# Weights of M as two row arrays, bulk loads behind the transposes, one sum moved ahead in the last unit of a masked attention layer

## The chip, the cores and the metric

One Trainium2 chip, all eight cores. Each core runs the same program on 512 of the 4,096 nodes and exchanges nothing with the others. The metric is the device time of the slowest core in microseconds. The engines of a core are TensorE (PE, with its weight loads as PEld), VectorE (DVE), ScalarE (ACT), GpSimd (POOL) and SyncE (SP), which issues every DMA of this kernel; 16 DMA engines carry them.

## What is computed

A pre-norm graph attention layer with a dense mask:

```python
h = jnp.maximum(_layernorm(x, axis=-1), 0.0)      # x: 4096 x 512
q = h @ W_q.T + b_q
k = h @ W_k.T + b_k
v = h @ W_v.T + b_v
z = scale * (q @ k.T)                             # 4096 x 4096
spare_z = z * adj_tensor
spare_z = jnp.where(spare_z == 0.0, -10000.0, spare_z)
out = jax.nn.relu(jax.nn.softmax(spare_z, axis=1) @ v)
return x + out
```

## The kernel before

**Algebra.** q and k are never formed. With M = W_q' W_k (contracted over the 512 output rows of both) a score is h M h', plus a term per query and a constant from the biases (terms that are the same for a whole row fall away only where nothing is masked, so they are kept: u, q_bias, b_term). A core makes M, then g = M' h for its own 512 rows, then scores against all 4,096 rows, and weighs h itself with the softmax weights p; W_v comes in at the very end. Numbers that TensorE multiplies stand as pairs of f16, high and low, and each product is three matmuls (HI_LO).

**Tiles.** h_all holds 32 tiles of 128 rows, first as x in f32, then in place as the pair. A quad is four tiles (one load_x of 1 MB; quad 0 in two halves, load_first_x). A group is eight tiles; unit n = 4*group + c stands for a group of keys and a block c of 128 queries, 16 units in all. Per unit: score(n, 0) and score(n, 1) on TensorE (12 matmuls each, the two halves of the group), evacuate of both on DVE (adds q_bias, multiplies by the adjacency, load_adj(n), 512 KB), mask, maximum and bias (find_bias) on DVE, exp and high_p on ACT, low_p on DVE, turn_p on SP (a transposing DMA from p_pair to pT), weigh(n) on TensorE (24 matmuls), add_o(n) on DVE, which fades and adds the sums o. TensorE does weigh(n-2) between the scores of unit n and n+1.

**Preparing h.** Per tile: row_stats on DVE, moments per quad, roots (quad 0 on DVE, others on POOL), rectify and high_h on ACT, low_h on DVE (from tile 16 on POOL), then turn_h(t) on SP: a transposing DMA of tiles t and t+1 from h_all into h_turned. A quad takes two of them; score(n, half) and g wait for the semaphore of their quad.

**Weights.** w_rows is a host array of 128 x 4 x 1026: W_k, W_q, b_q and b_k side by side, partition p holding rows 4p to 4p+3. W_PARTS loads row set e = 0 (in two pieces, load_first_w), e = 1, and e = 2, 3 together. It lies in the second half of h_turned, so turn_h(8), the first into that half, waits until M's products are done. M is 16 f32 products (product_m), four per e, with edge_row between; its norm (squares_of on ACT, totals through a matmul, then `norm_sq` and the scale `up` on DVE) is needed before high_m and low_m.

**Order.** Everything is written out by hand: each engine's list is in program order, and semaphores tie them. SP's list is one queue: a DMA is issued only when all before it are, and a turn_h or turn_p that waits for its data holds all behind it.

Of the kernel before, what the change touches and what calls it, by code (L numbers as in the profile page):

```python
# [5 lines left out]
F32 = mybir.dt.float32  # L6
# [20 lines left out]
UNITS = GROUPS * QT  # L27
# [17 lines left out]
H_TURNED = 4 * KC * HALF  # L45
# [1 line left out]
WARM_UPS = 10  # L47
POOL_ROOT_OPS = 12
G_COLS = ROWS // 2
W_COLS = 2 * DIM + 2  # L50
W_PARTS = (slice(0, 1), slice(1, 2), slice(2, KC))
HI_LO = ((0, 0), (1, 0), (0, 1))
HI, LO = 0, 1
# [9 lines left out]
WV_AT = 12  # L63


def adj_preln_attention(nc, x, adj_t, w_rows, wv_t, bv, out):
    ctx = ExitStack()
    with ctx:
        def sb(name, shape, dt):
# [10 lines left out]
        h_turned = sb("h_turned", [P, 2 * H_TURNED + 4 * KC], F16)  # L80
# [56 lines left out]
        h_pair = h_all[:, :, :].rearrange("p t n -> p (t n)").bitcast(F16).rearrange("p (t s n) -> p t s n", n=DIM, s=2)  # L137
        hT = h_turned[:, 0:2 * H_TURNED].rearrange("p (b h t s k n) -> p b h t s k n", b=2, h=2, t=QUAD, s=2, k=KC)

        w_all = h_turned[:, H_TURNED:H_TURNED + 2 * KC * W_COLS].bitcast(F32).rearrange("p (k n) -> p k n", k=KC)  # L140
        wk_all, wq_all = w_all[:, :, 0:DIM], w_all[:, :, DIM:2 * DIM]
        b_cols = [w_all[:, :, 2 * DIM + j] for j in range(2)]
        m_pair = o_sum[:, :, :].rearrange("p t n -> p (t n)").bitcast(F16).rearrange("p (s k n) -> p s k n", s=2, k=KC)
        edge_space = p_pair[1][:, :, :].rearrange("p s n -> p (s n)").bitcast(F32)
        w_row, u_part = edge_space[:, 0:DIM], edge_space[:, DIM:2 * DIM]
# [120 lines left out]
        def w_part(e):  # L266
            return min(e, 2)

        def w_sum(e):

            return 32 if e == 0 else 16

        def tile_runs(bank):
            return bank.rearrange("p (t n) -> p t n", n=P)
# [4 lines left out]
        def _(sp):  # L279
# [2 lines left out]

            def load_w(i):
                es = W_PARTS[i]
                sp.dma_start(w_all[:, es, :], w_rows[:, es, :]).then_inc(w_loaded[i], 16)

            def load_first_w():
                for cols in (slice(0, DIM), slice(DIM, W_COLS)):
                    sp.dma_start(w_all[:, 0, cols], w_rows[:, 0, cols]).then_inc(w_loaded[0], 16)

            def load_first_x(i):
                ts = slice(2 * i, 2 * i + 2)
# [2 lines left out]
            def load_x(g):  # L295
                sp.dma_start(h_all[:, QUAD * g:QUAD * g + QUAD, :], x_quads[g]).then_inc(x_loaded[g], 16)

            def load_adj(n):
                if n >= ADJ_BUFS:
                    sp.wait_ge(evacuated, score_at(n - ADJ_BUFS, 1) + 1)  # L300
                sp.dma_start(adj_buf[n % ADJ_BUFS][:, :], adj_t[n]).then_inc(adj_loaded[n % ADJ_BUFS], 16)
# [26 lines left out]
                                       p_pair[n % 2][:, :, :].rearrange("p s n -> p (s n)")  # L328
                                       ).then_inc(p_moved[n % 2], 16)

            load_first_w()
            load_w(1)
            load_first_x(0)
            load_first_x(1)
            load_w(2)
            load_x(1)
            load_adj(0)
            load_x(2)
            turn_h(0)
            turn_h(2)  # L340
            load_x(3)
            load_adj(1)
            load_x(4)
            turn_h(4)
            turn_h(6)
            load_adj(2)
            load_x(5)
            load_x(6)
            load_x(7)
            load_adj(3)  # L350
            turn_p(0)
            load_adj(4)
            turn_p(1)
            load_adj(5)
            turn_h(8)
            turn_h(10)
            turn_p(2)
            turn_h(12)
            turn_h(14)
            for n in range(QT, UNITS):  # L360
                turn_p(n - 1)
                if n + 2 < UNITS:
                    load_adj(n + 2)
# [370 lines left out]
        def _(dve):  # L734
# [270 lines left out]
            for n in range(QT, UNITS):  # L1005
                evacuate(n, 0)
                if n == QT:

                    for b in (4, 5):
                        for t in ROOTS[b]:  # L1010
                            row_stats(t)
                        moments(b)
                evacuate(n, 1)
                find_bias(n)
                add_o(n - 3)
                for t in STATS_IN.get(n, ()):
                    row_stats(t)
                if n in ROOTS_IN:
                    moments(ROOTS_IN[n])
                if n >= QT + 1:  # L1020
                    add_sum(n - 1)
                if n == WV_AT - 1:
                    dve.wait_ge(wv_squared, KC)
                    v.tensor_reduce(wv_square_sum[:, :], wv_squares[:, :], AX_X, ALU.add).then_inc(wv_square_sum_ready, 1)
                if n == WV_AT:
                    scale_wv()
                if n == WV_AT + 1:
                    for k in range(KC):
                        low_wv(k)
                low_p(n)  # L1030
# [54 lines left out]
```

## Time and profile before

| | before |
|---|---|
| device time, three runs | 233.13, 233.88, 234.43 us |
| median | 233.88 us |
| profiled execution, time | 233.43 us |
| its span, slowest core (core 5) | 231.6 us |
| spans of the eight cores | 227.0 to 231.6 us |
| PE busy | 219.3 us, 95% |
| DVE, ACT, POOL busy | 157.1, 106.2, 48.3 us |
| moved by DMA | 39.26 MB |

The span runs from the first to the last instruction of a core. A time in a chain or a timeline is counted from the start of that core's span. "PEclk" is TensorE's clock as the throttle granted it: 1.00 is 2.4 GHz, 0.50 is 1.2 GHz. SPq is SP's own queue: the time in which it issues a DMA; the DMA lands later.

### The profile page before, as it was taken

Reading aid. Unit: us, or ns where it says so; the run is one execution under the profiler, and the core shown is the slowest. Engines: PE = TensorE matmul, PEld = TensorE weight load, DVE = VectorE, ACT = ScalarE, POOL = GpSimd, SP = SyncE. Lnnn points to the kernel's source line nnn. Section 1 sums busy time; section 2 is a strip of 40 time slices with the busy share of each in tenths; the row PEclk is TensorE's granted clock in tenths of the full one; section 3 lists DMA queues with packets and bytes.
Section 4 is the critical chain, followed back from the end, with each engine's and each line's share of the span. In section 5 each row is a group of like instructions: output and inputs, shape, how many; then the busy total and the mean of one; then the engine's idle time right before and its main releaser. Section 6 shows DMA issues by size and latency. Waiting matters only on the chain.

```text
span 231.6 us, 3068 instructions; the slowest of 8 cores (227.0 to 231.6 us)
## 1 busy us (share of the span) xinstructions
PE 219.3 (95%) x1038; PEld 107.0 (46%) x1038; DVE 157.1 (68%) x338; ACT 106.2 (46%) x182; POOL 48.3 (21%) x115
## 2 busy tenths in 40 slices
PE   8999799989959999999999999999999999799993
PEld 7323374744424444444444444444444444345672
DVE  0289846969989598689885864636485964653533
ACT  2439639258749305849353719264452404231000
POOL 1000030050080017927733084130000000000000
PEclk9999979999988999999999999999999999999999
DMA  4899985779999994199987998949177075331211
GB/s 118 237 378 282 181 248 192 147 176 325 279 204 269 208 183 118 37 238 159 281 193 141 241 238 184 227 90 200 22 161 171 10 120 184 61 65 28 91 43 47
DMA packets 72287, 39.26 MB, mean 169 GB/s; under 512 B 67152, under 2 KB 67408, under 8 KB 71120
## 3 DMA queue, kind: packets, MB, share of 16 engines
q1 hardware_dynamic: 72272, 39.07, 74.4%
q8 instruction: 8, 0.13, 0.2%
q14 instruction: 7, 0.06, 0.1%
HBM read 21.24 MB, written 1.05 MB: 96 GB/s over the span
## 4 chain that ended last, share of the span: by engine, by line
PE 71%; DMA 12%; DVE 9%; ACT 3%; SPq 2%; issue 1%; ACTq 0%
PE o_bank L480 34%; PE z_bank L467 28%; DMA h_turned<-h_all 5%; DMA h_all<-x 4%; PE z_bank L506 4%; DMA pT<-p_pair 4%; DVE h_all L788 2%; DVE s_buf L829 2%; PE o_bank L449 2%; PE z_bank L480 1%; SPq L318 1%; DVE stats L745 1%; DVE mask L823 1%; DVE s_buf L815 1%; PE ht_bank L449 1%
## 5 line engine op out<-in xcount | busy, mean ns | idle before, releaser
L480 PE MATMUL o_bank<-h_all,pT 128*128 128x512 f16 (+1 forms) x384 | 84.6, 378 | 2.8 <-DMA pT<-p_pair 2.8
L467 PE MATMUL z_bank<-h_turned,g_pair 128*128 128x512 f16 x384 | 85.8, 379 | 0.8 <-DMA h_turned<-h_all 0.8
L480 PEld LDWEIGHTS o_bank<-h_all,pT 128*128 128x128 f16 x384 | 37.9, 99 | 46.6 <-DMA pT<-p_pair 3.3
L467 PEld LDWEIGHTS z_bank<-h_turned,g_pair 128*128 128x128 f16 x384 | 37.1, 98 | 47.1 <-issue 2.4
L644 ACT ACTIVATE s_buf<-s_buf,exp_bias,kappa 128x1024 f32<-128x1024 f32 x16 | 19.9, 1241 | 61.8 <-DVE neg_exp_bias L837 61.8
L815 DVE SCALAR_TENSOR_TENSOR s_buf<-z_bank,q_bias,adj_buf 128x512 f32<-128x512 f32 x32 | 23.6, 747 | 23.6 <-PE z_bank L467 23.5
L842 DVE TENSOR_TENSOR p_pair<-s_buf,p_pair 128x1024 f16<-128x1024 f32 x16 | 19.7, 1230 | 11.2 <-ACT p_pair L655 11.1
L413 POOL TENSOR_TENSOR h_all<-r_buf,h_all 128x512 f16<-128x512 f32 x16 | 20.7, 1305 | 29.6 <-ACT h_all L622 29.4
L745 DVE BATCH_NORM_STATS2 stats<-h_all 128x6 f32<-128x512 f32 x32 | 20.5, 681 | 2.2 <-DMA h_all<-x 2.1
L401 POOL TENSOR_TENSOR newton<-rstd 128x4 f32<-128x4 f32 x21 | 6.3, 298 | 71.6 <-DVE rstd L738 70.5
L613 ACT ACTIVATE r_buf<-h_all,shift,rstd 128x512 f32<-128x512 f32 x16 | 12.9, 809 | 11.5 <-POOL shift L409 11.5
L829 DVE CUSTOM_DVE_ANT_0 s_buf<-s_buf,mask,z_max 128x1024 f32<-128x1024 f32 x12 | 17.0, 1414 | 0.4
L655 ACT CAST p_pair<-s_buf 128x1024 f16<-128x1024 f32 x16 | 16.7, 1046 | 0.5
L430 PE MATMUL z_bank<-h_turned 128*128 128x512 f32 x32 | 15.5, 612 | 0.9 <-DMA h_turned<-w_rows 0.9
L823 DVE TENSOR_SCALAR mask<-s_buf,masked_z 128x1024 f32<-128x1024 f32 x16 | 12.7, 792 | 0.5
L622 ACT CAST h_all<-r_buf 128x512 f16<-128x512 f32 x16 | 9.9, 619 | 1.4
L856 DVE SCALAR_TENSOR_TENSOR o_sum<-o_sum,fade,o_bank 128x512 f32<-128x512 f32 (+1 forms) x12 | 8.6, 718 | 2.7 <-PE o_bank L480 2.7
L610 ACT ACTIVATE r_buf<-h_all,neg_mean 128x512 f32<-128x512 f32 x12 | 8.3, 712 | 4.7 <-DVE neg_mean L754 4.7
L430 PEld LDWEIGHTS z_bank<-h_turned 128*128 128x128 f32 x32 | 5.6, 189 | 10.3 <-issue 8.2
L506 PE MATMUL z_bank<-wv_pair,o_pair 128*128 128x512 f16 (+1 forms) x48 | 9.9, 352 | 0.3 <-issue 0.3
L662 ACT ACTIVATE o_pair<-ht_bank 128x512 f16<-128x512 f32 (+1 forms) x4 | 2.2, 539 | 16.3 <-PE ht_bank L494 16.3
L620 ACT ACTIVATE h_all<-r_buf,rstd 128x512 f16<-128x512 f32 x12 | 8.3, 717 | 2.5 <-POOL shift L409 1.9
(110 smaller groups left out, 182.5 us busy)
## 6 DMA issues: line engine op xcount, KB each, us to landing
adj_buf<-adj_t SPq DMA_DIRECT2D x16, 512.0 KB, 4.8
h_all<-x SPq DMA_DIRECT2D x7, 1024.0 KB, 12.8
h_turned<-w_rows SPq DMA_DIRECT2D x1, 1026.0 KB, 12.9
h_all<-x SPq DMA_DIRECT2D x2, 512.0 KB, 10.5
wv_all<-wv_t SPq DMA_DIRECT2D x1, 1024.0 KB, 7.0
wv_all<-x SPq DMA_DIRECT2D x1, 1024.0 KB, 5.6
out<-wv_all SPq DMA_DIRECT2D x3, 256.0 KB, 2.5
h_turned<-w_rows SPq DMA_DIRECT2D x1, 513.0 KB, 7.6
```

Of the source, the lines that this page charges most:

```text
L413: gp.tensor_tensor(h_pair[:, t, LO, :], r_of(t), h_pair[:, t, HI, :], ALU.subtract).then_inc(pool_lo_ready, 1)
L430: mm = pe.matmul(m_bank[d][:, :], wq_all[:, e, d * P:(d + 1) * P], wk_all[:, e, :], start=(e == 0), stop=(e == KC - 1))
L467: mm = pe.matmul(tile_runs(z_bank[i % Z_BANKS][:, :]), g_pair[:, b, k, c * P:(c + 1) * P], hT[:, k_group % 2, half, :, a, k, :], start=(k ...
L480: mm = pe.matmul(bank[:, cols], pT[n % 2][:, b, j, :], h_pair[:, GROUP_TILES * k_group + j, a, cols], start=(j == 0 and m == 0), stop=(j = ...
L506: mm = pe.matmul(y_bank[n][:, cols], o_pair[c % 2][:, a, k, :], wv_pair[:, b, k, cols], start=(k == 0 and m == 0), stop=(k == KC - 1 and m ...
L644: sc.activation(s_buf[n % S_BUFS][:, :], s_buf[n % S_BUFS][:, :], ACT.Exp, bias=exp_bias[:, n:n + 1], scale=kappa[:, 0:1], accum_out=p_sum ...
L655: sc.copy(p_pair[n % 2][:, 0, :], s_buf[n % S_BUFS][:, :]).then_inc(p_hi_ready, 1)
L745: v.bn_stats(stats[:, t, :], h_all[:, t, :]).then_inc(stats_ready, 1)
L815: v.scalar_tensor_tensor(out=s_buf[n % S_BUFS][:, cols], in0=z_bank[i % Z_BANKS][:, :], scalar=q_bias[:, n % QT:n % QT + 1], in1=adj_buf[n ...
L823: v.tensor_scalar(mask[:, :], s_buf[n % S_BUFS][:, :], 0.0, masked_z[:, 0:1], ALU.is_equal, ALU.mult).then_inc(mask_ready, 1)
L829: v.tensor_tensor_reduce(out=s, in0=s, in1=mask[:, :], scale=1.0, scalar=LOWEST if n < QT else z_max[:, n - QT:n - QT + 1], op0=ALU.add, o ...
L842: v.tensor_tensor(p_pair[n % 2][:, 1, :], s_buf[n % S_BUFS][:, :], p_pair[n % 2][:, 0, :], ALU.subtract).then_inc(p_lo_ready, 1)
```

## The change

Three things.

*Weights.* Two host arrays, wk_rows (W_k and b_q) and wq_rows (W_q and b_k), 512 x 513 each. load_w(i) issues one transfer from each, for rows e*128+p: a run of 513 f32 = 2,052 B per partition and row set, where w_rows had 2,048 to 8,208 B. Which row goes to which partition changes, and M and the norm are sums over all rows. Six transfers in place of four.

*SP's order.* turn_h(0) and turn_h(2) go ahead of load_adj(0) and load_x(2); load_x(3) to load_x(7) go later: x(4) behind adj(3), x(5) behind turn_p(1), x(6) and x(7) to the end of the steps of units 4 and 5; adj(5) behind turn_h(10).

*Last unit.* In unit 15 add_o(12) stands ahead of find_bias(15).

```diff
-W_COLS = 2 * DIM + 2
+W_COLS = DIM + 1
...
             def load_w(i):
                 es = W_PARTS[i]
-                sp.dma_start(w_all[:, es, :], w_rows[:, es, :]).then_inc(w_loaded[i], 16)
...
+                for w, rows in enumerate((wk_rows, wq_rows)):
+                    sp.dma_start(w_all[:, es, w, :], rows.rearrange("(e p) d -> p e d", p=P)[:, es, :]).then_inc(w_loaded[i], 16)
...
-            load_first_w()
+            load_w(0)
             load_w(1)
             load_first_x(0)
             load_first_x(1)
             load_w(2)
             load_x(1)
+            turn_h(0)
+            turn_h(2)
             load_adj(0)
             load_x(2)
-            turn_h(0)
-            turn_h(2)
+            load_adj(1)
             load_x(3)
-            load_adj(1)
-            load_x(4)
             turn_h(4)
             turn_h(6)
             load_adj(2)
-            load_x(5)
-            load_x(6)
-            load_x(7)
             load_adj(3)
+            load_x(4)
             turn_p(0)
             load_adj(4)
             turn_p(1)
-            load_adj(5)
+            load_x(5)
             turn_h(8)
             turn_h(10)
+            load_adj(5)
             turn_p(2)
             turn_h(12)
             turn_h(14)
...
+                if n in (QT, QT + 1):
+                    load_x(n + 2)
...
                 evacuate(n, 1)
+                if n == UNITS - 1:
+                    add_o(n - 3)
                 find_bias(n)
-                add_o(n - 3)
+                if n < UNITS - 1:
+                    add_o(n - 3)
```

SP's list from the last weights to the second pair of transposes, before (L285 is load_w, L296 load_x, L301 load_adj, L318 turn_h):

```order
L285 DMA h_turned<-w_rows 128x2052
L296 DMA h_all<-x 128x2048
L301 DMA adj_buf<-adj_t 128x1024
L296 DMA h_all<-x 128x2048
L318 DMA_TRANSPOSE h_turned<-h_all 128x16x128 x2
L296 DMA h_all<-x 128x2048
L301 DMA adj_buf<-adj_t 128x1024
L296 DMA h_all<-x 128x2048
L318 DMA_TRANSPOSE h_turned<-h_all 128x16x128 x2
```

and now (L283, L290, L295, L312):

```order
L283 DMA h_turned<-wk_rows 128x2x513
L283 DMA h_turned<-wq_rows 128x2x513
L290 DMA h_all<-x 128x2048
L312 DMA_TRANSPOSE h_turned<-h_all 128x16x128 x2
L295 DMA adj_buf<-adj_t 128x1024
L290 DMA h_all<-x 128x2048
L295 DMA adj_buf<-adj_t 128x1024
L290 DMA h_all<-x 128x2048
L312 DMA_TRANSPOSE h_turned<-h_all 128x16x128 x2
```

The last weights are two transfers, the first pair of transposes has 1.5 MB fewer in front of it, and as many MB as before stand between the pairs, with adj(0) and x(2) for x(4).

SP's list from turn_p(0) to turn_h(14), before (L327 is turn_p):

```order
L327 DMA_TRANSPOSE pT<-p_pair 128x16x128
L301 DMA adj_buf<-adj_t 128x1024
L327 DMA_TRANSPOSE pT<-p_pair 128x16x128
L301 DMA adj_buf<-adj_t 128x1024
L318 DMA_TRANSPOSE h_turned<-h_all 128x16x128 x2
L327 DMA_TRANSPOSE pT<-p_pair 128x16x128
L318 DMA_TRANSPOSE h_turned<-h_all 128x16x128 x2
```

and now (L321 is turn_p):

```order
L321 DMA_TRANSPOSE pT<-p_pair 128x16x128
L295 DMA adj_buf<-adj_t 128x1024
L321 DMA_TRANSPOSE pT<-p_pair 128x16x128
L290 DMA h_all<-x 128x2048
L312 DMA_TRANSPOSE h_turned<-h_all 128x16x128 x2
L295 DMA adj_buf<-adj_t 128x1024
L321 DMA_TRANSPOSE pT<-p_pair 128x16x128
L312 DMA_TRANSPOSE h_turned<-h_all 128x16x128 x2
```

x(5) has taken the place of adj(5) ahead of turn_h(8), and adj(5) stands between turn_h(10) and turn_p(2).

DVE's list in unit 15, before (L815 evacuate, L823 mask, L829 maximum, L835 and L837 the biases, L856 add_o, L865 add_sum):

```order
L815 SCALAR_TENSOR_TENSOR s_buf<-z_bank,q_bias,adj_buf 128x512 x2
L823 TENSOR_SCALAR mask<-s_buf,masked_z 128x1024
L829 ISA s_buf,z_max<-s_buf,mask,z_max 128x1024
L829 ISA z_max 128x1
L835 TENSOR_SCALAR exp_bias<-z_max,neg_kappa 128x1
L837 TENSOR_SCALAR neg_exp_bias<-z_max,kappa 128x1
L856 SCALAR_TENSOR_TENSOR o_sum<-o_sum,fade,o_bank 128x512
L865 SCALAR_TENSOR_TENSOR run_sum<-run_sum,fade,p_sum 128x1
```

and now (L809, L850, L817, L823, L829, L831, L859 in the same sense):

```order
L809 SCALAR_TENSOR_TENSOR s_buf<-z_bank,q_bias,adj_buf 128x512 x2
L850 SCALAR_TENSOR_TENSOR o_sum<-o_sum,fade,o_bank 128x512
L817 TENSOR_SCALAR mask<-s_buf,masked_z 128x1024
L823 ISA s_buf,z_max<-s_buf,mask,z_max 128x1024
L823 ISA z_max 128x1
L829 TENSOR_SCALAR exp_bias<-z_max,neg_kappa 128x1
L831 TENSOR_SCALAR neg_exp_bias<-z_max,kappa 128x1
L859 SCALAR_TENSOR_TENSOR run_sum<-run_sum,fade,p_sum 128x1
```

add_o(12) has moved ahead of five instructions of find_bias(15).

## Rows read from the trace of the kernel before

**Rows 1.** The list of cores: span and mean granted clock.

```profile
core 0: 228.1 us, clock 0.998
core 1: 231.4 us, clock 0.993
...
core 5: 231.6 us, clock 0.984
```

**Rows 2.** Chain of waits, core 5: start us, us, what held.

```profile
2.12 10.07 DMA h_all<-x
...
23.83 5.13 DMA h_turned<-h_all
...
47.91 2.78 PE z_bank L467 x12
...
58.19 8.21 DMA pT<-p_pair
...
66.45 12.22 PE o_bank L480 x48
...
86.44 7.77 PE z_bank L467 x36
```

**Rows 3.** Chain of waits, core 0.

```profile
25.23 0.17 DVE norm_sq L925
...
46.73 2.78 PE z_bank L467 x12
...
77.02 5.75 DMA h_turned<-h_all
...
82.91 7.93 PE z_bank L467 x36
```

**Rows 4.** Chain of waits, core 1.

```profile
26.46 0.17 DVE norm_sq L925
...
49.45 2.78 PE z_bank L467 x12
...
86.23 7.77 PE z_bank L467 x36
```

**Rows 5.** Windows, core 5: PE, PEld, DVE, ACT, POOL busy, PEclk, DMA share, GB/s.

```profile
2.00:4.00 2.00, 2.00 (x12) 2.00 (x11) 0.00 (x0) 0.23 (x2) 0.00 (x0) 1.00 0.68 220
...
12.00:14.00 2.00, 2.00 (x6) 0.66 (x6) 1.78 (x3) 0.00 (x0) 0.00 (x0) 1.00 1.05 435
30.00:32.00 2.00, 2.00 (x11) 1.38 (x10) 1.65 (x6) 0.55 (x1) 1.36 (x7) 0.50 0.89 270
```

**Rows 6.** DMA issues, core 5, around 8 us: x(2), KB, us to landing.

```profile
h_all<-x SPq DMA_DIRECT2D x1, 1024.0 KB, 15.9
```

**Rows 7.** Timeline of SP, core 5: start us, us of issuing, what.

```profile
8.00 0.78 SPq L296 DMA_DIRECT2D h_all<-x  x1
19.96 5.79 SPq L318 DMA_TRANSPOSE h_turned<-h_all  x2
...
41.05 5.12 SPq L318 DMA_TRANSPOSE h_turned<-h_all  x2
```

**Rows 8.** Timeline of DVE, core 5: the norm of M's factors.

```profile
24.70 0.16 DVE L925 TENSOR_SCALAR norm_sq<-o_bank 128x2 f32<-128x2 f32 x1 [0.59 <-PE o_bank L527]
```

**Rows 9.** Line 327 (turn_p), core 5, 80 to 180 us, ten transfers: time to landing.

```profile
DMA to landing us min/median/max: 4.3/4.5/5.8
```

**Rows 10.** Timeline of SP, core 0: turn_h(8) and turn_h(10).

```profile
66.51 5.30 SPq L318 DMA_TRANSPOSE h_turned<-h_all  x2
```

**Rows 11.** Timeline of PE, core 0: score(4,0), idle before it in brackets.

```profile
74.47 2.75 PE L467 MATMUL z_bank<-h_turned,g_pair 128*128 128x512 f16 x12 [1.67 <-DMA h_turned<-h_all]
```

**Rows 12.** Timeline of DVE, core 5, last unit: add_o(12), low_p(15).

```profile
201.36 0.74 DVE L856 SCALAR_TENSOR_TENSOR o_sum<-o_sum,fade,o_bank 128x512 f32<-128x512 f32 x1
...
203.93 1.23 DVE L842 TENSOR_TENSOR p_pair<-s_buf,p_pair 128x1024 f16<-128x1024 f32 x1 [1.70 <-ACT p_pair L655]
```

**Rows 13.** Timeline of PE, core 5: the first turn of o.

```profile
202.16 0.66 PE L494 MATMUL ht_bank<-ident,o_sum 128*128 128x128 f32 x4 [1.40 <-DVE o_sum L856]
```

More of the change, by code:

```diff
@@ L63, with adj_preln_attention @@
 WV_AT = 12
-def adj_preln_attention(nc, x, adj_t, w_rows, wv_t, bv, out):
+def adj_preln_attention(nc, x, adj_t, wk_rows, wq_rows, wv_t, bv, out):
     ctx = ExitStack()
@@ L138, in adj_preln_attention @@
         hT = h_turned[:, 0:2 * H_TURNED].rearrange("p (b h t s k n) -> p b h t s k n", b=2, h=2, t=QUAD, s=2, k=KC)
-        w_all = h_turned[:, H_TURNED:H_TURNED + 2 * KC * W_COLS].bitcast(F32).rearrange("p (k n) -> p k n", k=KC)
-        wk_all, wq_all = w_all[:, :, 0:DIM], w_all[:, :, DIM:2 * DIM]
-        b_cols = [w_all[:, :, 2 * DIM + j] for j in range(2)]
+        w_all = h_turned[:, H_TURNED:H_TURNED + 4 * KC * W_COLS].bitcast(F32).rearrange("p (k w n) -> p k w n", k=KC, w=2)
+        wk_all, wq_all = w_all[:, :, 0, 0:DIM], w_all[:, :, 1, 0:DIM]
+        b_cols = [w_all[:, :, j, DIM] for j in range(2)]
         m_pair = o_sum[:, :, :].rearrange("p t n -> p (t n)").bitcast(F16).rearrange("p (s k n) -> p s k n", s=2, k=KC)
@@ L267, in w_part @@
             return min(e, 2)
-        def w_sum(e):
-            return 32 if e == 0 else 16
         def tile_runs(bank):
@@ L284, in load_w @@
                 es = W_PARTS[i]
-                sp.dma_start(w_all[:, es, :], w_rows[:, es, :]).then_inc(w_loaded[i], 16)
-            def load_first_w():
-                for cols in (slice(0, DIM), slice(DIM, W_COLS)):
-                    sp.dma_start(w_all[:, 0, cols], w_rows[:, 0, cols]).then_inc(w_loaded[0], 16)
+                for w, rows in enumerate((wk_rows, wq_rows)):
+                    sp.dma_start(w_all[:, es, w, :], rows.rearrange("(e p) d -> p e d", p=P)[:, es, :]).then_inc(w_loaded[i], 16)
             def load_first_x(i):
@@ L428, in product_m @@
             def product_m(e, d):
-                pe.wait_ge(w_loaded[w_part(e)], w_sum(e))
+                pe.wait_ge(w_loaded[w_part(e)], 32)
                 mm = pe.matmul(m_bank[d][:, :], wq_all[:, e, d * P:(d + 1) * P], wk_all[:, e, :],
@@ L435, in edge_row @@
             def edge_row(e):
-                pe.wait_ge(w_loaded[w_part(e)], w_sum(e))
+                pe.wait_ge(w_loaded[w_part(e)], 32)
                 mm = pe.matmul(w_row_bank[0:1, :], b_cols[0][:, e:e + 1], wk_all[:, e, :], start=(e == 0), stop=(e == KC - 1))
@@ L591, in square @@
             def square(i, w, j, e):
-                act.wait_ge(w_loaded[w_part(e)], w_sum(e))
+                act.wait_ge(w_loaded[w_part(e)], 32)
                 if i >= 4:
@@ L776, in add_u @@
             def add_u(e):
-                dve.wait_ge(w_loaded[w_part(e)], w_sum(e))
+                dve.wait_ge(w_loaded[w_part(e)], 32)
                 if e == 0:
@@ L1064 @@
     x, adj = given["x"], given["adj"]
-    w_rows = _np.concatenate([given["L0_gnn_W_k"], given["L0_gnn_W_q"], given["L0_gnn_b_q"][:, None],
-                              given["L0_gnn_b_k"][:, None]], axis=1).reshape(P, KC, W_COLS)
-    shared = {"w_rows": w_rows, "wv_t": given["L0_gnn_W_v"].T, "bv": given["L0_gnn_b_v"]}
+    shared = {"wk_rows": _np.concatenate([given["L0_gnn_W_k"], given["L0_gnn_b_q"][:, None]], axis=1),
+              "wq_rows": _np.concatenate([given["L0_gnn_W_q"], given["L0_gnn_b_k"][:, None]], axis=1), "wv_t": given["L0_gnn_W_v"].T, "bv": given["L0_gnn_b_v"]}
     shared = {name: _np.ascontiguousarray(a) for name, a in shared.items()}
@@ L1081 @@
     out = nc.dram_tensor("out", (ROWS, DIM), F32, kind="ExternalOutput").ap()
-    adj_preln_attention(nc, args["x"], args["adj_t"], args["w_rows"], args["wv_t"], args["bv"], out)
+    adj_preln_attention(nc, args["x"], args["adj_t"], args["wk_rows"], args["wq_rows"], args["wv_t"], args["bv"], out)
     r = _run(nc, maps, core_ids=list(range(CORES)))
```

## The prediction, made before the kernel was run

> **What bounds the kernel now.** First the list of cores: eight cores run the same program and the slowest gives the time. Their spans differ by up to 4.6 us, cores 5 and 1 at the end with 231.6 and 231.4 us, core 0 at 228.1 [rows 1]. That spread is of use: the cores are eight versions of one schedule, and where a fast one differs from a slow one the profile shows what the difference costs.
>
> Next the chain of waits of three cores [rows 2 to 4]. I cut it at two places that all have: S, the start of the first matmuls that read the second half of the turned h (score(0,1); 47.91 us on core 5, 49.45 on core 1, 46.73 on core 0), and E, the start of the 36 z matmuls behind weigh(2) (86.44, 86.23, 82.91). Behind E TensorE is never held up for long until the last unit, and the span less E is the same everywhere: 231.6-86.44 = 145.2 us, 231.4-86.23 = 145.2, 228.1-82.91 = 145.2. So the span is S + (E-S) + 145.2, and the change is a question of three terms: what it does to S, to E-S (38.5, 36.8 and 36.2 us) and to the last unit.
>
> Behind S stands a serial line: first x, statistics, h, two transposing transfers, g, h again, two more transposes. On core 5 the chain enters g from the transfer that ends at 23.83+5.13 = 28.96 us [rows 2]; on cores 0 and 1 it enters it from DVE's norm at 25.23 and 26.46, which waits for the last products of M [rows 3, 4]. Where M is the gate, S follows DVE's norm by 46.73-25.23 = 21.5 us on core 0 and 49.45-26.46 = 23.0 on core 1. The 1.5 between them is TensorE's clock, which fell to 1.2 GHz while g was made: on core 5 the granted clock is 0.50 from 30 to 32 us, after a stretch in which TensorE waited [rows 5].
>
> **The bulk loads that go behind the first transposes.** adj(0) and x(2), 1.5 MB, were issued before turn_h(0). x(2) is issued at 8.00 us and needs 15.9 to land, so 23.9 [rows 6], while turn_h(0) is issued at 19.96 [rows 7]. The first pair of transposes takes 28.96-19.96 = 9.0 us. The second pair, issued at 41.05 with nothing in flight, has landed at 47.86, just ahead of S: 6.8 us [rows 2, 7]. In the new order the first pair finds nothing either: 2.2 us earlier, 26.8. That doesn't all count, since M's low half is not ready before about 27.4: DVE's norm on core 5 starts at 24.70 [rows 8], and the first low part of M ends 2.7 behind it. So core 5 becomes a core whose gate is M, S = 24.70+21.5 = 46.2 or, if the clock falls, 24.70+23.0 = 47.7. It had 47.91: 0.2 to 1.7 us gained. The loads themselves then follow the transposes; x(2) would land about 5 us behind 28, and its first reader waits for the four low parts of h at 42 us, so they cost nothing as long as that cover of 9 us stands.
>
> **The bulk loads that leave the way of turn_p(0).** Behind turn_h(6) stood adj(2), x(5), x(6), x(7) and adj(3), 4 MB. Now it is adj(2), adj(3), x(4), 2 MB. On core 5 turn_p(0), issued at 58.19, took 8.21 us against a median of 4.5 for the ten later ones [rows 2, 9], and TensorE, at the end of its scores at 63.6, waited 2.8 us and then, its clock down at 1.2 GHz for a while, took 12.22 us for 48 matmuls that elsewhere take twice 5.18 [rows 2]. 2 MB at 270 to 435 GB/s [rows 5] are through in 5 to 8 us, so by 56, before 58.19. With 4.5 us turn_p(0) lands at 62.7, ahead of the scores' end. Core 5 then looks as core 0 does, where the wait is absent and E-S is 36.2.
>
> **What is added to that stretch.** Two loads change places around turn_h(8) and turn_h(10): x(5), 1 MB, stands ahead in place of adj(5), 0.5 MB, and adj(5) now stands between turn_h(10) and turn_p(2). DVE, busy without a gap there, gives the h that turn_h(8) waits for about 19.8 us behind S, whatever the queue does, and turn_p(1) is now issued about 1 us earlier than on core 0, so x(5) has about 3 us before turn_h(8): just what 1 MB needs (2.4 to 3.9 us at 435 to 270 GB/s). On core 0 this pair, issued at 66.51 and landed just before 74.47, took 7.9 us against 6.8 free [rows 10, 11]: I take 1.1 back if x(5) is through, 0 if not, -1 if x(5) is still in flight. adj(5) behind turn_h(10) costs 0.5 MB, 1.2 to 1.9 us, and it counts: turn_p(2), turn_h(12) and turn_h(14) follow it on the one queue without a gap, and the wait for turn_h(14) is what ends last before E on core 0 [rows 3]. I take 1.5. So E-S = 36.2-1.1+1.5 = 36.6, between 35.7 and 38.5. For core 5 that is 1.9 less than now, for core 1 0.2 less, for core 0 0.4 more.
>
> **x(6) and x(7)** come two and three units later. Statistics of x(6) are due in unit 5, at about 101 us on core 5; it is issued at about 87 and lands by 95. x(7) goes ahead of turn_p(5), which TensorE wants 5 us after it lands now; 1 MB costs 2.4 to 3.9 of these. Nothing, then, but this cover is thin.
>
> **The weights.** Bytes are the same, 2.05 MB. The number of transfers goes from four to six, each about 0.42 us on SP's sequencer, and one of the two additional ones is ahead of the first x. The runs go from 2,048, 4,104 and 8,208 B, read at a step of 16,416 B, to runs of 2,052 B that lie end to end. Now from 2 to 4 us 220 GB/s arrive, from 12 to 14 us, when x is read in 4 KB and 8 KB runs and the last weights in 8,208 B runs, 435 [rows 5]; the first x is on its way from 2.12 to 12.19 us [rows 2], with 0.5 MB of its own and 1 MB of weights ahead of it, which at 435 GB/s would be under 4 us. Either the wide step of the reads or the start itself makes the first transfers slow; only the first is cured by the change. Bounds: nothing gained; or, if the early rate doubled, first x some 3.5 us sooner. Neither end moves S by its own size, since TensorE's 17.7 us of products of M, which start at the end of the warm-ups at best, then are the gate: DVE's norm at 23.7 at best. The value I take: the late cores (26.46 on core 1, where TensorE's wait before the first product also halved its clock) come to where core 5 is, 24.7, because the first part no longer lands after 6.7 us. Seen against it: the Trainium skill, "DMA: Bandwidth & Descriptors", section "How a descriptor splits into AXI transactions", says that a read which does not start on 256 B has the piece before it fetched as well. 2,052 B runs would by that carry about 1/8 more, an estimate from that page, against 1/16 for 4,104 B; it would cost some 0.3 us here. The same page's "Rules for kernel authors" ask for at least 1 MiB in a transfer, and the change cuts the one of 1,026 KB in two; the trace has both sides, 256 KB landing at a low rate and 1,026 KB at a high one, but not apart from their place in time.
>
> **The last unit.** add_o(12) goes ahead of mask, maximum and bias of unit 15. Now it ends at 201.36+0.75 = 202.1, and TensorE's turn of o, free from 200.8, starts at 202.16 after 1.40 us of waiting [rows 12, 13]. In the new place it ends at 199.75: all 1.36 are won there. But mask, maximum, exp and low_p(15) come 0.75 later, and so do add_o(13) and low_o(0), which run back to back behind low_p: low_p now ends at 203.93+1.23 = 205.1 [rows 12], add_o(13) at 206.1, low_o(0) at 206.7. New: low_p ends at 205.9, add_o(13) 206.5, low_o(0) 207.15. turn_o(1) wants both; it starts at 207.99 in the chain now and TensorE would reach it at 206.63. It waits until 207.2: 0.5 is given back, 0.8 us remain. Bounds 0.5 and 1.36. turn_p(15) is 0.75 later too, lands at 210.5, and is wanted at 215.8.
>
> **The sum.** Slowest core: S = 24.7+23.0 = 47.7 (clock fallen while g is made, as on six of eight cores), E-S = 36.6, rest 145.2-0.8: 228.7 us of span. The profiled execution took 233.43 us at a span of 231.6, 1.8 around it: 230.5 us, 2.9 below its own time and 3.4 below the median of the runs, 233.88.
>
> **Rivals.**
> *The weights land no earlier.* Core 1's line stays: 49.45+36.6+144.4 = 230.45, so 232.3 us. For it: x(0) is slow between 8 and 10 us too, when no first weights are due. Against: two cores that share a start differ, one is fast while the other is slow. 0.18.
> *The clock holds and the weights are fast.* S = 23.7+21.5 = 45.2: 226.2, so 228.0 us. For it: core 0, whose g was fed in small portions, kept full clock; the new order makes others alike. Against: core 1, fed so too, fell. 0.14.
> *A new wait behind turn_h(10).* TensorE stands about 1 us before score(4,0) and 1.4 before weigh(2), and if its clock then falls as it did at 66.45 (48 matmuls in 12.22 us, not 10.4), 1.9 more: 230.6, so 232.4 us. 0.12.
> *Slower than before: short runs starve M.* If the 2,052 B runs go at the rate of 2 to 4 us, the last 1,026 KB take 4.8 instead of 2.4 us; with 1 us more on the first part, DVE's norm on the slowest core is at 29.9, S at 52.9, the span at 52.9+36.6+144.4 = 233.9, so 235.7 us. It decides from about 2.7 us later than now: up to there the gains elsewhere pay for it. For it: six transfers of short unaligned runs. Against: the early rate is as low with long runs. 0.08.
> *The moves do nothing*, the time stays where it is, because a different core's worst transfer takes over each time: 0.05.
>
> **How the numbers follow.** Forecast, 230.5, 0.43. The range from 228.0 to 233.5 holds the forecast with its bounds, the fast rival's time, the late weights and the new wait. 0.5%, 1.2 us, is what a measurement tells from no change, so faster is under 232.7 and slower over 235.05: faster 0.43+0.14 and most of the second and fourth case, 0.77; same 0.15; slower 0.08.
>
> **What would show it.** Right: first pair of transposes in about 6.8 us; turn_p(0) landing in under 5 us on every core, no TensorE wait before weigh(0) and clock 1.00 there; waits of about 1 us before score(4,0) and weigh(2) instead; TensorE's wait before the first turn of o gone and about 0.5 before the second. Wrong: DVE's norm later than 26.5 us on any core, a wait for turn_p(5) or for statistics of x(5) or x(7), E-S above 38.

## The result, and the profile after

| | before | changed |
|---|---|---|
| device time, median of 18 runs each | 233.70 us | 235.38 us |
| lowest to highest | 232.72 to 235.04 | 234.15 to 237.53 |
| ratio changed to before, 95% interval | | 1.0073 [1.0048, 1.0099] |
| profiled execution, time | 233.43 us | 234.26 us |
| its slowest span | 231.6 us (core 5) | 232.5 us (core 7) |

The change makes the kernel slower by 0.7%, where 230.5 us was forecast and 228.0 to 233.5 was the range. Now and then an execution of any of these kernels is some per cent longer, the cores of one die at a lower clock; the ratios here and below leave those out. The list of cores of the changed kernel, against [rows 1]:

```profile
core 0: 229.5 us, clock 1.000
core 1: 231.6 us, clock 0.985
...
core 5: 232.0 us, clock 0.984
...
core 7: 232.5 us, clock 0.985
```

The chain of waits of core 7 has the two cuts of the prediction, S at 50.69 and E at 88.20 (columns as in [rows 2]):

```profile
5.59 11.54 DMA h_turned<-wq_rows
17.18 1.12 PE z_bank L424 x2
...
27.55 0.17 DVE norm_sq L919
...
50.69 2.78 PE z_bank L461 x12
...
77.06 5.74 DMA pT<-p_pair
82.85 5.35 PE o_bank L474 x24
88.20 7.77 PE z_bank L461 x36
```

The chain now starts at the last weights, not at x, and ahead of E it runs through turn_p(2), not through turn_h(14) as in [rows 3]. With the same two cuts on every core, the means over the eight cores of one profiled execution are, in us ("norm" is the time at which DVE starts on the norm of M's factors, "rest" the span behind E):

| kernel | norm | S | E-S | rest |
|---|---|---|---|---|
| before | 25.0 | 47.8 | 36.8 | 145.2 |
| changed | 26.0 | 48.4 | 37.8 | 144.3 |

**Weights.** TensorE's first product of e = 2, before and then in the changed kernel, both core 0 (timeline of PE; the wait ahead of it in brackets):

```profile
16.51 1.12 PE L430 MATMUL z_bank<-h_turned 128*128 128x512 f32 x2 [1.32 <-DMA h_turned<-w_rows]
```

```profile
17.57 1.13 PE L424 MATMUL z_bank<-h_turned 128*128 128x512 f32 x2 [2.37 <-DMA h_turned<-wq_rows]
```

The norm follows this product by 8.72 us (17.57 to 26.29 here). Before, TensorE stood 0.22 to 1.32 us for it on seven of the eight cores; now 0.81 to 2.47. On core 7 the wait is 2.47, and the products behind it are slower:

```profile
17.18 1.12 PE L424 MATMUL z_bank<-h_turned 128*128 128x512 f32 x2 [2.47 <-DMA h_turned<-wq_rows]
18.23 1.49 PE L432 MATMUL ht_bank<-h_turned 128*1 128x512 f32 x2
19.65 4.02 PE L424 MATMUL z_bank<-h_turned 128*128 128x512 f32 x6
```

Six products take 4.02 us, against 2.84 on core 0, where the wait was 2.37 and the granted clock stayed at 1.00. On core 7 it is 0.50 from 19 to 22 us, which is 1.2 GHz, and the norm comes 10.37 behind, at 27.55.

**The first pair of transposes** does what was forecast, and it is worth nothing where M is late. Where g starts on core 5, before and after:

```profile
29.01 1.31 PE L449 MATMUL o_bank<-h_turned,o_sum 128*128 128x256 f16 x9 [1.55 <-DMA h_turned<-h_all]
```

```profile
27.80 0.49 PE L443 MATMUL o_bank<-h_turned,o_sum 128*128 128x256 f16 x3
29.22 0.49 PE L443 MATMUL o_bank<-h_turned,o_sum 128*128 128x256 f16 x3 [0.93 <-DVE o_sum L787]
```

g starts 1.2 us earlier, and then waits 0.93 for M's low part on DVE. SP issues the pair in 4.7 us, where it took 5.79 [rows 7]. Between this pair and the next stand 3 MB now, adj(0), x(2), adj(1) and x(3), not 2.5 MB as before; on core 5 the DMA share is 0.00 from 39 to 41 us, ahead of the second pair, so they are through in time.

**Between S and E.** turn_p(0) lands 4.5 us behind its issue on core 5, where it took 8.21 [rows 2], and the wait of 2.8 us with its fallen clock is gone. Others have come in its place. The means over the cores: before, TensorE stood 1.2 us ahead of weigh(0), 1.0 ahead of score(4,0) and 0.2 for turn_h(14) at E; now it is 0, 1.9 and 0, and 1.2 ahead of weigh(2). PE of cores 2 and 5 of the changed kernel:

```profile
74.92 2.75 PE L461 MATMUL z_bank<-h_turned,g_pair 128*128 128x512 f16 x12 [1.45 <-DMA h_turned<-h_all]
78.84 5.35 PE L474 MATMUL o_bank<-h_all,pT 128*128 128x512 f16 x24 [1.17 <-DMA pT<-p_pair]
```

```profile
77.96 4.44 PE L461 MATMUL z_bank<-h_turned,g_pair 128*128 128x512 f16 x12 [3.43 <-DMA h_turned<-h_all]
82.42 5.35 PE L474 MATMUL o_bank<-h_all,pT 128*128 128x512 f16 x24
```

and SP's issues of x(5) and of turn_h(8) with turn_h(10), again core 2, then core 5:

```profile
64.07 0.58 SPq L290 DMA_DIRECT2D h_all<-x  x1
67.17 4.42 SPq L312 DMA_TRANSPOSE h_turned<-h_all  x2
```

```profile
65.53 0.56 SPq L290 DMA_DIRECT2D h_all<-x  x1
68.23 7.07 SPq L312 DMA_TRANSPOSE h_turned<-h_all  x2
```

The times to landing of x(5), core 2 and then core 5 (DMA issues):

```profile
h_all<-x SPq DMA_DIRECT2D x1, 1024.0 KB, 5.6
```

```profile
h_all<-x SPq DMA_DIRECT2D x1, 1024.0 KB, 8.1
```

The pair is issued 3.1 and 2.7 us behind x(5), so on both cores x(5) is still in flight; it is on all eight, with 5.6 to 8.1 us to landing. Where x(5) takes longest the pair does too: 4.42 us to issue on core 2, 7.07 on core 5. Core 5 then stands 3.43 us, its 12 matmuls take 4.44 us in place of 2.75 (granted clock 0.50 from 79 to 81 us), and all behind is that much later. Where this wait is short, the one for turn_p(2) follows: 1.17 to 1.75 us on six cores, because adj(5) stands ahead of it; it takes 5.6 to 6.1 us to land, where such a transfer took 4.5 [rows 9].

**Last unit**, core 5, PE, against [rows 13]:

```profile
201.71 0.60 PE L488 MATMUL ht_bank<-ident,o_sum 128*128 128x128 f32 x4
202.15 5.34 PE L474 MATMUL o_bank<-h_all,pT 128*128 128x512 f16 x24
208.20 0.63 PE L488 MATMUL ht_bank<-ident,o_sum 128*128 128x128 f32 x4 [0.71 <-DVE o_pair L866]
```

The first turn of o doesn't wait, the second waits 0.71: the rest behind E is 144.3 on all cores, 0.9 less.

### The profile page after: what moved, and what is told of

Its sections match the earlier page's. It is cut to its first block, busy times and chain, and to the rows that moved or that the text cites. A ratio compares the mean times of both kernels' runs of the same rounds, so it can differ in the third digit from the quotient of the medians.

```text
span 232.5 us, 3070 instructions; the slowest of 8 cores (228.4 to 232.5 us)
## 1 busy us (share of the span) xinstructions
PE 219.0 (94%) x1038; PEld 106.8 (46%) x1038; DVE 156.2 (67%) x338; ACT 106.1 (46%) x182; POOL 46.3 (20%) x115
## 4 chain that ended last, share of the span: by engine, by line
PE 66%; DVE 12%; DMA 9%; issue 4%; ACT 4%; SPq 2%; DVEq 0%; ACTq 0%
PE o_bank L474 27%; PE z_bank L461 27%; DMA h_turned<-wq_rows 5%; PE z_bank L500 4%; PE z_bank L424 3%; DMA pT<-p_pair 2%; DVE s_buf L823 2%; DMA h_turned<-h_all 2%; SPq L283 2%; DVE mask L817 1%; ACT r_buf L604 1%; PE o_bank L443 1%; PE z_bank L474 1%; DVE stats L739 1%; PE ht_bank L432 1%
## 5 line engine op out<-in xcount | busy, mean ns | idle before, releaser
L474 PE MATMUL o_bank<-h_all,pT 128*128 128x512 f16 (+1 forms) x384 | 82.9, 372 | 1.7 <-DMA pT<-p_pair 1.7
L461 PEld LDWEIGHTS z_bank<-h_turned,g_pair 128*128 128x128 f16 x384 | 37.1, 98 | 48.8 <-issue 4.0
L809 DVE SCALAR_TENSOR_TENSOR s_buf<-z_bank,q_bias,adj_buf 128x512 f32<-128x512 f32 x32 | 23.6, 748 | 23.2 <-PE z_bank L461 23.1
L407 POOL TENSOR_TENSOR h_all<-r_buf,h_all 128x512 f16<-128x512 f32 x16 | 19.6, 1227 | 33.4 <-ACT h_all L616 33.2
L395 POOL TENSOR_TENSOR newton<-rstd 128x4 f32<-128x4 f32 x21 | 5.8, 276 | 71.6 <-DVE rstd L732 70.5
L424 PE MATMUL z_bank<-h_turned 128*128 128x512 f32 x32 | 16.7, 651 | 2.5 <-DMA h_turned<-wq_rows 2.5
L823 DVE CUSTOM_DVE_ANT_0 s_buf<-s_buf,mask,z_max 128x1024 f32<-128x1024 f32 x12 | 17.0, 1414 | 0.4
L817 DVE TENSOR_SCALAR mask<-s_buf,masked_z 128x1024 f32<-128x1024 f32 x16 | 12.1, 756 | 0.5
L424 PEld LDWEIGHTS z_bank<-h_turned 128*128 128x128 f32 x32 | 6.1, 206 | 12.8 <-issue 9.4
L850 DVE SCALAR_TENSOR_TENSOR o_sum<-o_sum,fade,o_bank 128x512 f32<-128x512 f32 (+1 forms) x12 | 8.6, 719 | 2.4 <-PE o_bank L474 2.4
```

The source lines that it names most:

```text
L407: gp.tensor_tensor(h_pair[:, t, LO, :], r_of(t), h_pair[:, t, HI, :], ALU.subtract).then_inc(pool_lo_ready, 1)
L461: mm = pe.matmul(tile_runs(z_bank[i % Z_BANKS][:, :]), g_pair[:, b, k, c * P:(c + 1) * P], hT[:, k_group % 2, half, :, a, k, :], start=(k ...
L474: mm = pe.matmul(bank[:, cols], pT[n % 2][:, b, j, :], h_pair[:, GROUP_TILES * k_group + j, a, cols], start=(j == 0 and m == 0), stop=(j = ...
L809: v.scalar_tensor_tensor(out=s_buf[n % S_BUFS][:, cols], in0=z_bank[i % Z_BANKS][:, :], scalar=q_bias[:, n % QT:n % QT + 1], in1=adj_buf[n ...
L817: v.tensor_scalar(mask[:, :], s_buf[n % S_BUFS][:, :], 0.0, masked_z[:, 0:1], ALU.is_equal, ALU.mult).then_inc(mask_ready, 1)
L823: v.tensor_tensor_reduce(out=s, in0=s, in1=mask[:, :], scale=1.0, scalar=LOWEST if n < QT else z_max[:, n - QT:n - QT + 1], op0=ALU.add, o ...
```

## The experiments

Kernels 1 to 4, 5 to 8, 9 to 12, 13 to 16 and 17 to 18 each ran on one chip, 6 to 12 executions of each, and each ratio is to the kernel before on that chip. The norm, S, E-S and rest are means over the eight cores of one execution, as above. How far such a mean wanders by itself can be seen in the six kernels whose weights are loaded as before (before, e2, e3, e4, e10, e11): the norm is at 24.6 to 25.3 us in them.

**One part at a time.** The kernel before with the two weight arrays alone:

> The kernel before with the two weight arrays alone. Theory A (the six transfers of 2,052 B runs bring the last weights later): the last part lands at 17 to 17.6 us instead of 16.0, DVE's norm starts about 1 us later (mean of the cores 26.0 for 25.0), and the time is 0.5 to 1.0 us above the kernel before. Rival B (the weights are only late in the changed kernel because less is queued behind them or by the scatter of one execution): norm at 25.0, time within 0.3 us of before.

1.0068 [1.0034, 1.0102]; norm 26.7, S 49.4, E-S 36.6, rest 145.1. PE of core 0:

```profile
18.00 1.60 PE L424 MATMUL z_bank<-h_turned 128*128 128x512 f32 x2 [2.94 <-DMA h_turned<-wq_rows]
19.53 1.87 PE L432 MATMUL ht_bank<-h_turned 128*1 128x512 f32 x2
```

With SP's new order alone:

> The kernel before with the new order of SP alone. Theory A: S (start of score(0,1)) comes earlier, a mean of 47.2 us for 47.8, since the first pair of transposes is free and M stays the gate; the stretch from S to the 36 scores behind weigh(2) grows by about 1 us (turn_p(2) behind adj(5)); the time is within 0.7 us of before, on either side. Rival C (the order is wholly good and only the weights hurt): the stretch doesn't grow, the time is 1.5 us or more below before. Rival D (the order alone is the loss): 1 us or more above before.

1.0073 [1.0039, 1.0106]; norm 25.1, S 47.5, E-S 38.4. With the move in the last unit alone:

> The kernel before with add_o(12) ahead of find_bias(15) alone. Theory A: 0.8 to 0.9 us below the kernel before, all of it between the last maximum and the second turn of o; TensorE's wait for the first turn (1.40 us) is gone and one of 0.7 us for the second is there. Rival: since the slowest core differs from run to run the gain doesn't show, within 0.3 us.

0.9991 [0.9962, 1.0021]; the rest is 144.5, 0.7 less, which is within this interval. So there are two losses, one in S from the weights and one in E-S from the order, and a small gain in the rest. They don't add up to the whole: alone, S is 1.6 us later and E-S 1.6 longer; in the changed kernel it is 0.6 and 1.0. Why they are smaller together no run shows.

**adj(5) alone is not it.** Old weights, the new order with adj(5) behind turn_h(14), and the last unit's move:

> The old weights, the new order with adj(5) issued behind turn_h(14) instead of between turn_h(10) and turn_p(2), and the move in the last unit. Theory A: turn_p(2) lands within 4.5 to 5 us of its issue, TensorE's wait for it is under 0.6 us, the stretch from S to the 36 scores is 36.0 us or less, and the time is 2 us or more below the kernel before (231.5 to 232). Rival D (x(5) ahead of turn_h(8) is the cost, not adj(5)): the stretch stays at 37.5 and the time at 233.

1.0040 [1.0011, 1.0069]. It was expected at 231.5 to 232 us and took 234.27. The wait before weigh(2) is gone on all cores. On cores 0, 2 and 7 E-S is 35.5 to 35.8, as hoped; on the other five 37.9 to 41.5. PE of core 5:

```profile
77.47 5.28 PE L467 MATMUL z_bank<-h_turned,g_pair 128*128 128x512 f16 x12 [3.69 <-DMA h_turned<-h_all]
```

All 12 at 1.2 GHz, 0.44 us each. What remains of the new order in this stretch is x(5).

**x(5) alone.**

```diff
             load_x(4)
+            load_x(5)
             turn_p(0)
             load_adj(4)
             turn_p(1)
-            load_x(5)
             turn_h(8)
```

In the kernel before with the new order:

> The kernel before with SP's new order alone (which took 1.0073 of before), and in it only x(5) moved: behind x(4), ahead of turn_p(0), not between turn_p(1) and turn_h(8). Theory A (x(5) in flight slows turn_h(8) and turn_h(10), and the long wait takes the clock down): TensorE's wait before score(4,0) 1.5 us or less on all cores where it was up to 3.3, its 12 matmuls in 2.75 us everywhere where they took up to 4.35, E-S from 38.5 down to 37.2; turn_p(0) lands without a wait of TensorE over 0.5. Ratio about 1.002. Theory B (adj(5) ahead of turn_p(2) is all of it): no change, 1.007.

1.0010 [0.9980, 1.0041]; E-S 36.6 on the mean and 36.4 to 37.1 over the cores, where it had been 37.3 to 39.8. PE of core 3 with x(5) ahead of turn_h(8), and with x(5) moved:

```profile
76.55 4.10 PE L467 MATMUL z_bank<-h_turned,g_pair 128*128 128x512 f16 x12 [3.26 <-DMA h_turned<-h_all]
```

```profile
76.12 2.75 PE L467 MATMUL z_bank<-h_turned,g_pair 128*128 128x512 f16 x12 [0.77 <-DMA h_turned<-h_all]
80.57 5.35 PE L480 MATMUL o_bank<-h_all,pT 128*128 128x512 f16 x24 [1.70 <-DMA pT<-p_pair]
```

and SP of the second, where the pair is through in 4.36 us (6.96 in the first):

```profile
69.06 4.36 SPq L318 DMA_TRANSPOSE h_turned<-h_all  x2
73.46 1.18 SPq L301 DMA_DIRECT2D adj_buf<-adj_t  x1
74.75 3.67 SPq L327 DMA_TRANSPOSE pT<-p_pair  x1
```

The 1.70 us before weigh(2) are adj(5)'s. On all cores the pair is now issued in 4.3 to 4.6 us, and the wait before score(4,0) is 0.6 to 0.8. The same line moved in the changed kernel:

> The changed kernel with one line moved: x(5) behind x(4), ahead of turn_p(0). As in e10_order_x5_up the wait before score(4,0) falls from 1.4 to 3.4 us to 0.6 to 0.9, its 12 matmuls take 2.75 us on every core, E-S goes from 37.8 to 36.6 on the mean, and the time to 234.0 to 234.6, ratio 1.002 to 1.004: what then remains over the forecast is the weights (norm 26.0) and 1.7 us before weigh(2).

1.0017 [0.9985, 1.0050]; norm 26.1, E-S 36.7: the loss of the order is undone, that of the weights stays.

**Why the weights are late.** Four kernels on one chip, all the kernel before but for its weights. Its three loads cut in two by columns:

> The kernel before with the old w_rows array, each of its three loads cut in two by columns: six transfers in runs of 2,052 B, read at the old step of 16,416 B. Three theories for the last weights, which land at about 16.0 us before and at 16.1 to 17.6 with the two arrays alone. Run length (short runs carry fewer bytes in the same time wherever they lie): as with the two arrays, the first product of e = 2 at about 17.2 us, DVE's norm 26.7 on the mean of the cores, some 0.5 to 0.7% slower. Number of transfers (the last is issued 1.1 us later and waits behind more): the same. Order in DRAM (runs end to end cost, the wide step doesn't): as before, 16.0 and 25.0, no change.

1.0056 [1.0026, 1.0086], norm 26.8. One array in the new order of rows:

> The kernel before with one array whose rows go to partitions as in the changed kernel (row e*128+p), still four transfers, runs of 4,104 B in e = 1, 2 and 3. Run length: between the two, the product of e = 2 at 16.0 to 16.6 us, norm at 25.0 to 25.7. Number of transfers: as before, 16.0 and 25.0. Order in DRAM: as with the two arrays, 17.2 and 26.7.

0.9979 [0.9945, 1.0013], norm 25.1. The two arrays with padded rows (cut: the host arrays get the same pitch in zeros):

```diff
+W_PITCH = 576
...
-                    sp.dma_start(w_all[:, es, w, :], rows.rearrange("(e p) d -> p e d", p=P)[:, es, :]).then_inc(w_loaded[i], 16)
+                    sp.dma_start(w_all[:, es, w, :], rows.rearrange("(e p) d -> p e d", p=P)[:, es, 0:W_COLS]).then_inc(w_loaded[i], 16)
```

> The two arrays alone, with rows padded to 576 columns, 2,304 B, so that each run of 2,052 B starts on a multiple of 256 B; six transfers. Run length and number of transfers: as with the two arrays, 17.2 and 26.7, 0.5 to 0.7% slower. Alignment (the Trainium skill, DMA: Bandwidth & Descriptors, How a descriptor splits into AXI transactions): 0.3 us earlier than with the two arrays, 16.9 and 26.4.

0.9988 [0.9954, 1.0023], norm 24.6. Four transfers in runs of 2,052 B:

> The old layout with one float between W_k's part and W_q's, so that the same four transfers as before go in runs of 2,052 B. Run length: as with the two arrays, product of e = 2 at 17.2 us, norm 26.7. Number of transfers: as before, 16.0 and 25.0, no change in time. This is the run that tells these two apart.

1.0080 [1.0049, 1.0111], norm 26.4. The number of transfers falls: four are as slow as six, and the padded six are fast. So does the new order of rows, which e6_joint_rows has. Run length alone falls too, since the padded arrays have the same runs of 2,052 B and are fast. Padding in the changed kernel:

> The changed kernel with one thing altered: the rows of both weight arrays padded to 576 columns, 2,304 B. If the start of the runs is what delayed the weights, the product of e = 2 goes from 17.1 to 15.9 us, DVE's norm on the mean of the cores from 26.0 to 24.6, S from 48.4 to about 47.2, and the time 1.0 to 1.4 us below the changed kernel: 234.0 to 234.4, ratio to before 1.002 to 1.003. It stays above before because the waits in front of score(4,0) and weigh(2) remain (E-S 37.8). If it was chance in the one profile, 235.4 as the changed kernel.

1.0027 [0.9996, 1.0057], norm 25.0, S 47.4.

Padding looked like the work of the start of each run, so the next two took that away:

> The two arrays alone, rows padded by one float more than in e7_padded: pitch 2,308 B, so nearly the same distance between rows and nearly the same bytes skipped, but the runs start off 256 B again. Start of the run: as with the unpadded arrays, DVE's norm at 26.4 to 26.8 on the mean of the cores, ratio 1.005 to 1.008. Distance or a hole between rows: as e7_padded, 24.6 and 0.999.

> The two arrays alone at a pitch of 2,112 B, a multiple of 64 B and not of 256. If only starts on 256 B help: norm 26.4 to 26.8, ratio 1.005 to 1.008. If 64 B are enough: 24.6 and 0.999.

0.9997 [0.9958, 1.0036] and 0.9995 [0.9968, 1.0021], norm 24.7 and 24.8; on the same chip e16_after_x5_up, with rows end to end, had 26.1. Starts off 256 B, and at 2,308 B off 64 B as well, are as good as any. The theory of the start is wrong; in the two arrays what helped was the hole behind each row. DMA at the start, core 0, windows (last columns: clock, DMA share, GB/s), rows end to end and pitch 2,308 B:

```profile
2.00:4.00 2.00, 2.00 (x12) 2.00 (x11) 0.00 (x0) 0.23 (x2) 0.00 (x0) 1.00 0.51 191
10.00:16.00 6.00, 5.06 (x12) 1.41 (x10) 4.15 (x19) 1.88 (x5) 0.00 (x0) 1.00 0.93 323
```

```profile
2.00:4.00 2.00, 2.00 (x12) 2.00 (x11) 0.00 (x0) 0.23 (x2) 0.00 (x0) 1.00 1.12 274
10.00:16.00 6.00, 5.54 (x13) 1.65 (x11) 4.16 (x18) 1.31 (x3) 0.00 (x0) 1.00 1.03 361
```

With rows end to end the DMA share from 2 to 4 us is 0.47 to 0.70 over the cores, with this pitch 0.86 to 1.12. That isn't the reason by itself: e8_four_short has 0.85 to 1.04 there and is slow, e6_joint_rows 0.64 to 0.81 and is not. Padding the long runs too:

> The joint array of e6_joint_rows (four transfers, runs of 4,104 B) at a pitch of 4,352 B, 17 times 256. Start of the run: the longer runs lose half as much by a wrong start, so the norm goes from 25.1 to about 24.4, ratio 0.995 to 0.999. If the start matters for short runs alone: 25.1, 0.998.

0.9983 [0.9954, 1.0013], norm 24.7: no difference that can be told. A hole of one float, and a wide one in the old layout:

> The two arrays alone at a pitch of 2,056 B, one float of hole behind each row. If rows without any hole between them are what costs, the norm is at 24.6 to 24.9 us on the mean of the cores as with the pitches 2,112, 2,304 and 2,308 B, ratio 0.999. If the hole must be wide (60 B was enough), 26.4 to 26.8 and 1.005 to 1.008.

> e8_four_short with 63 floats in place of one between the parts: still four transfers and runs of 2,052 B, now 2,304 B apart within a partition and 18,432 B from partition to partition. If the narrow hole (4 B) made that kernel slow, the norm goes from 26.4 to 24.6 to 25.0, ratio 0.998 to 1.001. If it is short runs at a wide step between partitions, 26.4 and 1.006 to 1.009 as before.

0.9994 [0.9955, 1.0033] with norm 26.0, and 1.0051 [1.0009, 1.0093] with norm 25.5. On this chip the kernel before took 235.7 us, against 233.5 on the others, so the norms of these two can't be laid beside the others, and for the first kernel ratio and norm disagree. A hole doesn't help in the old layout: in e5_six_cut the runs of one transfer lie 4,104 B apart, and the norm is 26.8. So short runs are slow end to end and in the old layout, and fast only in the two arrays with a hole of 60 B or more. How wide the hole must be, and why, stays open.

**A version that beats both.** Old weights, the last unit's move, the first pair of transposes ahead of adj(0) and x(2), and:

```diff
             load_x(4)
+            load_x(5)
             turn_p(0)
             load_adj(4)
             turn_p(1)
-            load_x(5)
+            load_adj(5)
             turn_h(8)
             turn_h(10)
-            load_adj(5)
...
-                if n in (QT, QT + 1):
-                    load_x(n + 2)
+                if n == QT:
+                    load_x(6)
+                    load_x(7)
```

> The kernel before with the last unit's move and an order in which the first pair of transposes is ahead of adj(0) and x(2), x(4) and x(5) are behind adj(3) ahead of turn_p(0), adj(5) is again ahead of turn_h(8), and x(6) and x(7) are both issued in unit 4. If x(5) and adj(5) where they were put are the whole loss of E-S: wait before score(4,0) 1 to 1.5 us, before weigh(2) none, E-S 35.6 to 36.6 on all cores, rest 144.5; S unchanged at 47.5 on the mean, 49.4 on the slowest. Span 229.5 to 230.5, time 231.3 to 232.3, ratio 0.990 to 0.994.

231.52 us, ratio 0.9896 [0.9865, 0.9927], from six executions; norm 24.6, S 47.1, E-S 35.5, rest 144.8. Its slowest cores, and PE of core 3, without a wait before weigh(2):

```profile
core 0: 228.6 us, clock 0.993
...
core 4: 228.2 us, clock 0.991
```

```profile
75.48 2.75 PE L468 MATMUL z_bank<-h_turned,g_pair 128*128 128x512 f16 x12 [1.01 <-DMA h_turned<-h_all]
78.07 5.34 PE L481 MATMUL o_bank<-h_all,pT 128*128 128x512 f16 x24
```

With the padded arrays on top:

> The order and the last unit's move of e11_x5_adj5 with the two weight arrays at a pitch of 2,304 B. Norm 24.6 on the mean of the cores and at most 25.3, S 46.7 and at most 48.4; E-S 35.6 to 36.6; rest 144.5. Span 228.5 to 229.5, time 230.3 to 231.3, ratio 0.986 to 0.990, 0.5 to 1 us below e11_x5_adj5.

231.43 us, 0.9900 [0.9870, 0.9931]; norm 24.7, E-S 35.6. The further 0.5 to 1 us didn't come: the padded arrays are as good as the old layout, not better.

## Why the prediction was wrong

The forecast was S 47.7, E-S 36.6 and rest 144.4 on the slowest core. The profiled core 7 has 50.69, 37.51 and 144.3: 3.0 and 0.9 us too much, 0.1 too little, in all the 3.8 us between spans of 228.7 and 232.5.

*The weights: wrong sign.* The step that failed is "the late cores ... come to where core 5 is, 24.7": the slowest has its norm at 27.55, which is 2.85 of the 3.0 us in S. What follows the norm was right: S comes 21.4 us behind it on four cores and 23.1 to 23.7 on the others, for 21.5 and 23.0. The first half of the step held too: the first product starts at 5.4 to 5.8 us on the four late cores, which had 6.3 to 6.8. But the working followed the first part of the weights and not the last. TensorE already stood for the last on seven cores, 1.32 us on core 0, so any delay there went straight to the norm: +1.0 us on the mean, and 1.65 more on core 7, where the wait took the clock along. The rival of short runs had the place right and was given 0.08, with a point of decision at 2.7 us; the norm came at 27.55 on the slowest core, not at 29.9, and that was enough because the gains that were to pay for it stayed away. The rule of the Trainium skill on reads that start off 256 B ("DMA: Bandwidth & Descriptors", section "How a descriptor splits into AXI transactions") made 0.3 us of it. e7_padded seemed to bear it out and to be much larger; e13_pitch_2308 then showed the same gain with starts off 256 B, so on this kernel that rule isn't the cause. The size of the transfers, on which the same page's "Rules for kernel authors" ask for 1 MiB, isn't it either: e8_four_short keeps the one of 1,026 KB and is slow, e7_padded cuts it in two and is fast. What it is about packed short rows that costs stays open.

*First pair of transposes: right in its mechanism.* Nothing in flight, g no longer waits for it, M is the gate. Of the 0.2 to 1.7 us that it was to bring on core 5 nothing shows: its S is 48.45, 23.6 behind its norm, and the mean S is 47.5 against 47.8 with the order alone.

*turn_p(0): right.* It lands in 4.4 to 4.5 us, and no wait is left before weigh(0).

*x(5) ahead of turn_h(8): the second step that failed.* The working had three cases, 1.1 back, 0, or 1 lost if x(5) was still in flight, and took the first, because 1 MB was to be through in 2.4 to 3.9 us. It took 5.6 to 8.1, so the third case came on every core. The 2.4 to 3.9 are the bytes over rates read at other places [rows 5]; the profile's page of the kernel before has a median of 4.8 us to landing for the 512 KB of an adj load. On core 7 the wait before score(4,0) is 1.65 us, where e10_order_x5_up has 0.6 to 0.8: this is the 0.9 in E-S. On cores 1 and 5 it is 2.2 and 3.4, and then comes the clock, which the sum left out. Moving x(5) alone gave the loss in E-S back, 38.4 to 36.6, and 36.6 is what the sum had with x(5) out of the way; so this is shown. The rival of a new wait behind turn_h(10), 1 us and 1.9 for the clock, named the place and the price of the clock, 1.7 here.

*adj(5) ahead of turn_p(2): right.* 1.5 was taken; 1.6 to 1.8 stand in e10_order_x5_up, but before weigh(2), not behind turn_h(14). With adj(5) back ahead of turn_h(8), in e11_x5_adj5, E-S is 1.1 shorter, not 1.7, since the wait before score(4,0) is then 0.8 to 1.6.

*x(6) and x(7): right.* No wait ahead of weigh(5) on cores 5 and 7. The cover is as thin as it was called: with the order alone core 5 waits 0.81 us there.

*Last unit: right*, 0.9 for 0.8, with 0.71 given back for 0.5.

## What to carry to other kernels

Ask of a load which part of it ends last, and price the change on that part: a first transfer that lands earlier pays nothing if the last of the same operand lands later and its reader already waits. A bulk load just ahead of transposing transfers on one queue should be through before them, and its bytes over the best rate seen aren't its time: 1 MB took 5.6 to 8.1 us here, not 2.4 to 3.9. The price is that of the wait plus the clock that can fall behind it. Where rows of some 2 KB lie end to end, try a padded pitch, and try a second one before believing a rule on why it helps.

## What was not expected of the hardware

Rows of 2,052 B end to end landed the last weights 1.2 us later than the same rows 2,112, 2,304 or 2,308 B apart (first product of e = 2 at 17.2 against 15.9 to 16.1 us, means over the cores). With runs of 4,104 B end to end the norm was not later than before (e6_joint_rows); with runs of 2,052 B in the old layout it was later by as much as end to end (e5_six_cut, e8_four_short). The trace doesn't say why.

turn_h(8) and turn_h(10) took 4.1 to 4.6 us to issue with no load just ahead (e10_order_x5_up, e16_after_x5_up), 4.4 to 7.1 with the 1 MB of x(5) issued 2.7 to 3.1 us ahead (the changed kernel), and 8.8 with 1.7 us (e4_order_last_adj5, core 4). The head start doesn't order them: 2.0 us ahead gave 5.3 (e9_after_padded, core 1). The time that x(5) itself took did: from 5.6 us to landing with 4.4 to issue the pair, to 8.1 with 7.1. Why it takes longer on some cores the traces don't tell.

The 12 matmuls of score(4,0) took 2.75 us after every wait up to 2.06 us, 4.10 to 4.44 after waits of 2.10 to 3.58, with one exception of 2.75 after 2.32 (e13_pitch_2308, core 3), and 5.28 after 3.69 and 4.59.
